# A graph network on 50,000 nodes: the node table without the input in it

### What is the reference?

```python
h = maximum(layernorm(x), 0)
x = x + gat_conv(gat_conv(h, W1, ...), W2, ..., residual=True)   # 4 heads, softmax over a node's edges
h = maximum(layernorm(x), 0)
msg = relu(concat(h[src], h[dst], edge_attr) @ mW1 + mb1) @ mW2 + mb2
agg = segment_sum(msg, src)
x = x + h + relu(concat(h, agg) @ uW1 + ub1) @ uW2 + ub2
```

### Which lines change?

The table `Xfull`, which held `x` plus layer 2's output, becomes `Y`, which holds layer 2's output alone. It is filled with zeros from on-chip memory in 100 transfers in place of the 98 copies of `x`, and the scatters write without an add. The message and dense stages load a row of `x` and a row of `Y` and add them on VectorE ahead of the statistics. The message stage thus issues eight gathers a group in place of four. Beside that: `meta` is loaded at the end of stage A, the first rows and keys of the message stage at the end of stage B, the first tiles of the dense stage at the end of the message stage; `fetch_sums` moves ahead of the last two pairs; in layer 1 TensorE's `products` goes ahead of `turn`; in the message stage VectorE's `scale` goes ahead of `prepare`.

```diff
-                        sp.dma_start(Xfull[starts_at[k]:starts_at[k + 1], :], x[starts_at[k]:starts_at[k + 1], :]).then_inc(copied, 16)
+                        sp.dma_start(pieces[k], nought[:, :]).then_inc(filled_y, 16)
...
+                    sp.wait_ge(filled_y, 16 * FILLS)
+                    for s in range(RING):
+                        sp.wait_ge(row_out[s], 16 * len(range(s, TILES, RING)))
+                    for a, b in ((0, SPREAD), (SPREAD, P)):
+                        sp.dma_start(meta[a:b, :, :], sorted_rows[a:b, :, SC:XROW]).then_inc(meta_in, 16)
...
+                    sp.wait_ge(row_out, 16 * TILES)
+                    for g in range(UN):
+                        sp.dma_start(rows[:, g, :, :], by_src[g * G + 1:(g + 1) * G + 1, :].rearrange("(j p) w -> p j w", p=P)).then_inc(rows_in[g], 16)
...
-                            pool.indirect_dma_start(out=Xfull, out_offset=bass.IndirectOffsetOnAxis(ap=put_i[:, t:t + 1], axis=0),
+                            pool.indirect_dma_start(out=Y, out_offset=bass.IndirectOffsetOnAxis(ap=put_i[:, t:t + 1], axis=0),
                                                     in_=h1[:, G_ % FR, j, :], in_offset=None,
-                                                    bounds_check=N_NODES - 1, oob_is_err=False,
-                                                    compute_op=ALU.add).then_inc(x_out[G_ % FR], 16)
+                                                    bounds_check=N_NODES - 1, oob_is_err=False).then_inc(x_out[G_ % FR], 16)
...
-                    pool.wait_ge(copied, 16 * COPIES)
                     t = EARLY
                     for G_ in range(PAIRS):
+                        if G_ == PAIRS - 2:
+                            fetch_sums(R2, q_out, 1)
                         write_x1(G_)
...
                     for T in range(PAIRS + 3):
+                        if T >= 3:
+                            products(T - 3)
                         if T < PAIRS:
                             turn(T)
-                        if T >= 3:
-                            products(T - 3)
...
+                        for tile, table in ((xin, x), (yin, Y)):
+                            for j in range(GT):
+                                for q in range(2):
+                                    pool.indirect_dma_start(
+                                        out=tile[:, s, j, q, :], out_offset=None, in_=table,
+                                        in_offset=bass.IndirectOffsetOnAxis(ap=idx[:, s, j, q:q + 1], axis=0)).then_inc(x_in[s], 16)
...
-                    pipelined(dve, [(prepare, 1), (scale, 5), (stats, 4), (split_att, 4), (flags, 4), (scan, 7), (lo_agg, 7), (lo_hid, 6), (evac_att, 5),
+                    pipelined(dve, [(scale, 5), (prepare, 1), (stats, 4), (split_att, 4), (flags, 4), (scan, 7), (lo_agg, 7), (lo_hid, 6), (evac_att, 5),
...
                     def stats(g, s, i):
                         n = tiles(g)
-                        dve.wait_ge(x_in[s], 16 * i + 16)
+                        dve.wait_ge(x_in_d[s], 32 * i + 32)
+                        dve.tensor_tensor(xt[:, s, 0:n, :], xt[:, s, 0:n, :], yt[:, s, 0:n, :], ALU.add)
+                        dve.drain()
                         for j in range(n):
                             dve.bn_stats(st[:, j, :], xt[:, s, j, :])
```

More of the change, by code:

```diff
@@ L53 @@
 LEAD = 7
-COPIES = TILES
-COPY_TABLE = 12
+FILLS = 100
+assert N_NODES % FILLS == 0 and N_NODES // FILLS * D % P == 0
+FILL = N_NODES // FILLS * D // P
+TABLE_AT = 12
 assert RING % 2 == 0
@@ L72, in build @@
     F2 = dram("F2", [EDGES + 1, FROW], F32)
-    Xfull = dram("Xfull", [N_NODES, D], F32)
+    Y = dram("Y", [N_NODES, D], F32)
     GS = dram("GS", [EDGES, HIDDEN], F32)
@@ L164, in make_onehot @@
             return eng.tensor_scalar(out_lo, iota_t[:, 0:P], lo[:, k, t:t + 1], None, ALU.is_equal)
-        copied = sem("x_copied")
+        filled_y = sem("y_filled")
+        meta = fb("meta", [P, TILES, HEADS + 2])
+        meta_in = sem("meta_in")
+        sorted_rows = by_dst.rearrange("(p t) w -> p t w", t=TILES)
         with ExitStack() as c:
@@ L206, in build @@
             sentinel = t_("sentinel", [1, ROW], I32)
+            nought = t_("nought", [P, FILL])
             cnt_ps, cnts_ps = ps_in(c, "a_cnt"), ps_in(c, "a_cnts")
@@ L260, in _ @@
                                  attr.bitcast(I32)[FULL_PARTS * TILES:N_EDGES, :].unsqueeze(0)).then_inc(a_in, 16)
-                    starts_at = [k * N_NODES // COPIES for k in range(COPIES + 1)]
-                    for k in range(COPIES):
+                    pieces = Y.rearrange("n d -> (n d)").rearrange("(k p c) -> k p c", k=FILLS, p=P)
+                    for k in range(FILLS):
                         sp.wait_ge(normed, min(TILES, k + 2))
-                        if k == COPY_TABLE:
+                        if k == TABLE_AT:
                             sp.wait_ge(table_made, 1)
                             sp.dma_start(end_of.rearrange("(p n) o -> p (n o)", p=P), end_d[:, :]).then_inc(table_up, 16)
-                        sp.dma_start(Xfull[starts_at[k]:starts_at[k + 1], :], x[starts_at[k]:starts_at[k + 1], :]).then_inc(copied, 16)
+                        sp.dma_start(pieces[k], nought[:, :]).then_inc(filled_y, 16)
                     sp.wait_ge(table_up, 16)
@@ L320, in _ @@
                     dve.memset(pay[:, :, :], 0).then_inc(pay_set, 1)
+                    dve.memset(nought[:, :], 0.0)
                     dve.memset(zrow[:, :], 0.0).then_inc(z_set, 1)
@@ L641, in build @@
         mw1, mw2, uw1, uw2 = (split[name] for name, _, _ in WEIGHTS)
+        rows = sb("m_rows", [P, UN, GT, ROW], I32)
+        keys = sb("m_keys", [1, UN, G + 1], I32)
+        rows_in = [sem(f"rows_in{s}") for s in range(UN)]
         with ExitStack() as c:
@@ L659, in build @@
             FR = 4
-            meta = t_("meta", [P, TILES, HEADS + 2])
             srci = t_("srci", [P, TILES], I32)
@@ L722, in build @@
             C_ps = ps("C")
-            (meta_in, consts, flat_made, v_made, shifted, key_row, diag_made0, flags_made, flags_turned, idx_made,
+            (consts, flat_made, v_made, shifted, key_row, diag_made0, flags_made, flags_turned, idx_made,
              top_local, top_turned, top_scanned, top_back, diff_made, exp_made, sum_local, sum_turned, sum_scanned, sum_back,
              found_in, weights_done) = (sm(n) for n in (
-                 "meta_in", "consts", "flat_made", "v_made", "shifted", "key_row", "diag_made0", "flags_made", "flags_turned",
+                 "consts", "flat_made", "v_made", "shifted", "key_row", "diag_made0", "flags_made", "flags_turned",
                  "idx_made", "top_local", "top_turned", "top_scanned", "top_back", "diff_made", "exp_made", "sum_local",
@@ L754, in build @@
                 "r2_ready", "f2_even", "mw1e_in", "mw1e_hi", "hi_made", "lo_made", "fix_low"))
-            sorted_rows = by_dst.rearrange("(p t) w -> p t w", t=TILES)
             h1_rows = H1.rearrange("(p t) w -> p t w", t=TILES)
@@ L777, in _ @@
                 def _(sp):
-                    for a, b in ((0, SPREAD), (SPREAD, P)):
-                        sp.dma_start(meta[a:b, :, :], sorted_rows[a:b, :, SC:XROW]).then_inc(meta_in, 16)
                     sp.wait_ge(mw1e_zero, 1)
@@ L832, in _ @@
                             load_weights((G_ - FREE_AT) // PER_CHUNK)
+                    sp.wait_ge(row_out, 16 * TILES)
+                    for g in range(UN):
+                        sp.dma_start(rows[:, g, :, :], by_src[g * G + 1:(g + 1) * G + 1, :].rearrange("(j p) w -> p j w", p=P)).then_inc(rows_in[g], 16)
+                        with nc.allow_non_contiguous_dma(reason="the sources alone, of rows"):
+                            sp.dma_start(keys[:, g, :], by_src[g * G:(g + 1) * G + 1, 0:1].rearrange("e o -> o e")).then_inc(rows_in[g], 16)
                 @block.gpsimd
@@ L911, in _ @@
                         t += 1
-                    fetch_sums(R2, q_out, 1)
                     pool.wait_ge(xf_made, 1)
                     pool.sem_inc(apart, 1)
-                    pool.indirect_dma_start(out=Xfull, out_offset=bass.IndirectOffsetOnAxis(ap=edge_i[:, 1:2], axis=0),
-                                            in_=ofix[:, :], in_offset=None, bounds_check=N_NODES - 1, oob_is_err=False,
-                                            compute_op=ALU.add).then_inc(x1fix_out, 16)
+                    pool.indirect_dma_start(out=Y, out_offset=bass.IndirectOffsetOnAxis(ap=edge_i[:, 1:2], axis=0),
+                                            in_=ofix[:, :], in_offset=None, bounds_check=N_NODES - 1, oob_is_err=False).then_inc(x1fix_out, 16)
                     for s in range(FR):
@@ L1470, in build @@
         end_phase()
+        NT = 2
+        xt = sb("u_xt", [P, UN, NT, D])
+        yt = sb("u_yt", [P, UN, NT, D])
+        x_in_d = [sem(f"xt_in{s}") for s in range(UN)]
         with ExitStack() as c:
@@ L1480, in sm @@
                 return phase_sem("m_" + name)
```

(39 more changed lines are left out.)

### Where does the old version spend its time?

How to read it: one execution, slowest core, us unless ns; L and a number is a source line. 1 busy time by engine, 2 the same in 40 slices (tenths; PEclk the granted TensorE clock), 3 DMA queues, 4 the chain that set the end, 5 groups by cost and what they waited for, 6 DMA issues and landing times. The chain is left out here.

```text
span 3235.1 us, 58691 instructions
## 1 busy us (share of the span) xinstructions
PE 2627.2 (81%) x18015; PEld 2287.8 (71%) x18015; DVE 2461.4 (76%) x6899; ACT 1626.4 (50%) x3553; POOL 1609.4 (50%) x1491
## 2 busy tenths in 40 slices
PE   6888844568500029999999989999999999999999
PEld 2666634543200029999999879999999999999998
DVE  8777768869834636666666578888888888888887
ACT  1766625644433514444444355555555555555554
POOL 3777737337788753333333044444444444444443
PEclk7999977989855559999999989999999999999999
DMA  4878747959356932222222133333232233333232
GB/s 100 248 240 240 242 100 229 293 146 100 61 110 138 203 63 74 80 80 80 80 80 80 49 101 90 93 96 95 89 95 92 89 95 95 90 92 95 88 94 68
DMA packets 313535, 377.98 MB, mean 117 GB/s; under 512 B 104218, under 2 KB 244323, under 8 KB 311847
## 3 DMA queue, kind: packets, MB, share of 16 engines
q1 hardware_dynamic: 233190, 263.67, 26.8%
q0 software_dynamic: 80224, 112.94, 16.3%
HBM read 302.17 MB, written 207.16 MB: 157 GB/s over the span
## 5 line engine op out<-in xcount | busy, mean ns | idle before, releaser
L1823 POOL DMA_INDIRECT u_gb<-GS,u_idx x391 | 396.0, 1013 | 773.1 <-ACT u_gb L1913 706.3
L1981 PE MATMUL u_O_ps<-low,u_uT_hi 128*128 128x256 f32 x3128 | 428.7, 279 | 0.0
L1960 PE MATMUL u_U_ps<-low,u_hT_hi 128*128 128x512 f32 x1564 | 428.4, 396 | 0.0
L1544 POOL DMA_INDIRECT m_xin<-Xfull,m_idx x196 | 200.1, 1021 | 420.4 <-ACT m_xn L1665 357.9
L1981 PEld LDWEIGHTS u_O_ps<-low,u_uT_hi 128*128 128x128 f32 x3128 | 393.2, 188 | 0.0
L1933 ACT ACTIVATE u_xn<-u_xt,u_nmr,u_rstd 128x256 f32<-128x256 f32 x391 | 214.1, 595 | 337.4 <-DVE u_nmr L1863 337.4
L1960 PEld LDWEIGHTS u_U_ps<-low,u_hT_hi 128*128 128x128 f32 x1564 | 294.3, 188 | 71.9
L1881 DVE SCALAR_TENSOR_TENSOR u_uT_lo<-u_uT_ps,u_uT_hi 128x512 fp32r<-128x512 f32 x391 | 251.9, 686 | 85.8 <-ACT u_uT_hi L1939 79.3
L1939 ACT ACTIVATE u_uT_hi<-u_uT_ps 128x512 fp32r<-128x512 f32 x391 | 212.4, 596 | 150.3 <-PE u_uT_ps L1971 145.9
L1913 ACT ACTIVATE u_gb<-ub1r 128x512 f32<-128x512 f32 x391 | 225.6, 624 | 94.8 <-DVE u_ua L1893 84.6
L1960 PE MATMUL u_U_ps<-low,u_hT_lo 128*128 128x512 f32 x782 | 263.8, 418 | 2.5 <-DVE u_hT_lo L1875 2.5
(11 more groups left out here) (366 smaller groups left out, 6895.6 us busy)
## 6 DMA issues: line engine op xcount, KB each, us to landing
u_xt<-Xfull SPq DMA_DIRECT2D x195, 256.0 KB
out_dram<-u_ot SPq DMA_DIRECT2D x195, 256.0 KB, 2.7
Xfull<-in_x SPq DMA_DIRECT2D x78, 510.0 KB
R<-b_acc SPq DMA_DIRECT2D x98, 256.0 KB, 2.5
GS<-m_gs SPq DMA_DIRECT2D x49, 512.0 KB, 4.3
F<-b_high SPq DMA_DIRECT2D x49, 260.0 KB, 4.2
b_fring<-by_dst SPq DMA_DIRECT2D x49, 256.0 KB, 3.8
H<-b_h SPq DMA_DIRECT2D x49, 256.0 KB, 3.6
```

The costliest lines, as they stand in the source:

```text
L1544: pool.indirect_dma_start(out=xin[:, s, j, q, :], out_offset=None, in_=Xfull, in_offset=bass.IndirectOffsetOnAxis(ap=idx[:, s, j, q:q + 1] ...
L1823: pool.indirect_dma_start(out=gb[:, s, j, :], out_offset=None, in_=GS, in_offset=bass.IndirectOffsetOnAxis(ap=idx[:, s, j:j + 1], axis=0), ...
L1960: mm = pe.matmul(U_ps[j][:, :], hT[h_part][:, k, j * P:(j + 1) * P], uw1[w_part][:, k, :], start=((w_part, h_part) == PARTS[0] and k == 0) ...
L1981: mm = pe.matmul(O_ps[:, j * D:(j + 1) * D], uT[u_part][:, j, m, :], uw2[w_part][:, m, :], start=((w_part, u_part) == PARTS[0] and m == 0) ...
```

### How long did it take before?

| what | value |
| --- | --- |
| time, median of 3 runs | 3235.43 us (3235.14 to 3238.24) |
| the profiled execution | 3236.87 us, span 3235.1 us |
| busy: TensorE / VectorE / ScalarE / GpSimd | 81% / 76% / 50% / 50% |
| accumulating scatter L894, GpSimd | 98 of them, mean 1688 ns, 165.4 us |
| `by_src` row scatter L886, GpSimd | 98 of them, mean 1006 ns, 98.6 us |
| gathers of the message stage, L1544, GpSimd | 196 of them, mean 1021 ns |

### Faster or slower?

New time over old: 1.0139, so slower.

The changed kernel took 3280.70 us (median of 4 runs, 3278.97 to 3283.60), the kernel before 3235.28 us. The ratio is 1.0139, with a 95% interval of 1.0122 to 1.0157: slower by 1.4%, and above the top of the range that was given.

A forecast was written before the change was run, and what follows sets the result against it. It took GpSimd to pace layer 2 and TensorE to bound the message and dense stages. 3235 - 40 - 10 + 5 + 40 = 3230 us, stated as 3224 since VectorE may lose less; range 3172 to 3276.

The forecast's parts named there:

- TensorE bounds the dense stage: Dense stage: TensorE is always busy, with VectorE at 532 of 600 us; a step takes 6.9 us.
- the add leaves VectorE full: Dense stage: VectorE works 6.1 us of a 6.9 us step; the new add costs 0.69 us plus a drain.
- Something holds up the two-element `u_nmr`: Dense stage: `u_nmr` already averages 702 ns, so 0.2 us a step is taken, 40 us lost over 196 steps.
- The way to the other side: Dense stage: VectorE, hold-ups kept, needs 7.3 us a step, 80 us more, time 3270 us; slower overall was given 0.38.
- Layer 2 saves 40 us: Layer 2: plain scatters take 67 us off GpSimd, of which 40 us reaches the end.
- chain of some 3.8 us a pair: Layer 2: VectorE and ScalarE's own chain, from one `b_fring` add to the next, limits the scatter saving.
- the 26 counted: Layer 2, first 20 pairs, with row scatters beside: 20 x 1.3 us saved.
- the 14 counted: Layer 2, pairs after the first 20: 14 us saved.
- The seams save 10 us: Between stages: earlier loads of metadata, rows and dense tiles take some 10 us off.
- the doubled gathers cost 5: First message group: eight gathers in place of four give 5 us of the seams' saving back.

### Why was the prediction wrong?

The forecast was 3224 us, a small gain; the change measured 3280.7 us, a loss of 45. The cause of the loss is the dense stage, 123 us longer, and in it two things together: VectorE's new add, and GpSimd's addition of the output bias, during which a VectorE instruction with two on-chip inputs (the two-element `u_nmr`, at times the new add) stands still. Taking away either one gives more than the whole loss back: without the add 3148.8 us, without GpSimd's addition 3146.9 us, and with the addition kept but moved to a moment when VectorE reads PSUM, 3146.9 us.

The kernel before shows the same standstill, in its timeline (start, duration, engine, line): `u_nmr` and GpSimd's addition end together, at 2403.98 and 2403.96 us, and the next `u_nmr` takes 0.16 us.

```profile
2402.66 1.30 POOL L1831 TENSOR_TENSOR u_res<-u_res,ub2r 128x512 f32<-128x512 f32 x1
2402.76 1.22 DVE L1863 SCALAR_TENSOR_TENSOR u_nmr<-u_mv,u_rstd 128x2 f32<-128x2 f32 x1
...
2409.69 0.16 DVE L1863 SCALAR_TENSOR_TENSOR u_nmr<-u_mv,u_rstd 128x2 f32<-128x2 f32 x1
```

- *TensorE bounds the dense stage, and the add leaves VectorE full.* The first half was right for the kernel before, where TensorE is busy all of the time. VectorE is full only if its hold-ups are counted in. Its work in a step, the add included and nothing held up, is 545 us of every 600, or 6.2 us of a step of 6.9. So the add by itself fits.
- *Something holds up the two-element `u_nmr`, and I take 0.2 us a step, 40 us in all.* This is the step that failed. The profile before already showed a mean of 702 ns for an instruction that takes 0.16 us when nothing disturbs it; the forecast named the symptom and did not ask who held it, and its 0.2 us is worked out from no row. With the add in the step the standstill grew from about 0.54 to 0.88 us a step, most of it at `u_nmr`. It came as often as before, in every second step, but lasted longer: a held `u_nmr` took 1.96 us for 1.21 on average, as it now began some 0.6 us ahead of the addition's recorded start and not 0.1 us behind it. VectorE's step went to 7.1 us busy and 7.55 in all, and the term was 123 us, three times its size. Against the 1362 to 1364 us that the stage took without the standstill or without the add, it is about 131 us. The way to the other side that was named, 7.3 us a step and 3270 us, looks at the right place and is still too small: it kept the old hold-ups, and they grew. That 3270 us lies within 11 us of the measured time is in part luck, as its 43 us too few in the dense stage met 31 us too few saved ahead of it.
- *Layer 2 saves 40 us, not the 67 us that GpSimd's scatters lose, as VectorE and ScalarE's chain of some 3.8 us a pair sets the pace after that.* The size held, the reason only in part. Placing and layer 2 together took 42 us less; with the accumulate alone put back the kernel took 3326.9 us, 46 us more. But no chain of 3.8 us sets the pace: GpSimd itself still does in the first 20 pairs (5.7 us each), then for about nine pairs VectorE and ScalarE do (5.3 us each, where GpSimd's waits for VectorE's rows went from 8 us with the accumulate to 24), and the other pairs take 2.7 us each, less than the chain was said to need. The first 20 pairs saved 20 us for the 26 counted; the others saved 15 us for the 14 counted, which is luck; and some 5 of the 42 us came at the stage's end.
- *The seams save 10 us, the doubled gathers cost 5.* Up to the start of layer 1 the kernel came 12.8 us sooner, which no run split further. The message stage took 7.9 us longer; its first large products began 31.2 us after the stage's start instead of 25.9, which fits the 5 us, and the rest was not traced.
- *Nothing was counted for layer 1.* There the forecast missed 29 us. TensorE's products moved ahead of the transposes of a later pair, which had stood in front of them and waited. With that order alone put back the kernel took 3308.1 us, 27 us more.

So -12.8 - 29.0 - 42.0 + 7.9 + 122.8 makes, up to rounding, the +46.8 us between the two profiled executions. That the terms ahead of the dense stage came to 76 us, where 45 were forecast, hid part of the one that was too small.

### What carries over to other kernels?

When a tiny instruction shows a long mean, find which instruction of another engine ends when it ends, before adding work to its engine. Here the hold-up cost nothing while VectorE had room (without the new add, `u_nmr` was held to 685 ns on average and TensorE never waited), and most of it once the room was used up: 0.88 us a step held, the step 0.69 us longer (7.55 us for 6.86). GpSimd's addition did no harm beside VectorE's instructions that read PSUM: putting it first in GpSimd's list, one step earlier, gave 134 us back. And where an engine works through its list in order, as TensorE does here, put the work whose inputs are ready ahead of the work that waits: 27 us in layer 1.

### What was not expected of the hardware?

VectorE can be held by an addition of GpSimd that, by the recorded starts, begins after it. The `u_nmr` of 1.88 us began 0.58 us ahead of GpSimd's addition, while a gather's issue was running (2404.32 to 2405.32), and still ended with the addition. Of the 87 held `u_nmr` 86 began in that way, at most 0.72 us ahead of the addition. The gather's issue alone does not hold it: with GpSimd's addition left out, 189 of the 196 `u_nmr` began while a gather's issue ran, and each took 0.16 us. A profile's times on GpSimd are rough, so whether the addition takes hold ahead of its recorded start is not shown.

The reverse seems to hold too, though no run changed it alone. With the addition moved, the gather's issue that began during VectorE's add took 1.40 us, the one ahead of it 1.01 us; over the stage the 189 that began during the add took 1.32 us on average, the 154 that no add overlapped 1.01 us. With GpSimd's addition left out, where all but 3 of 391 began outside the add, the mean from 2200 to 2600 us was 997 ns. GpSimd had time to spare, and the two kernels took the same 3146.9 us.
